# Conditioned projection and gated FFN in float32 on one core: the FFN's products in the Strassen scheme, down at the end

## What was changed

Gate and up are regarded as one product of a 2 x 2 block matrix (gate and up by the two halves of the input features) with another (the halves of the input features by the two halves of the tokens), and down as one of (two halves of the output features by even and odd chunks) with (even and odd chunks by the two halves of the tokens). Each is made with seven block products in place of eight, in Winograd's form of the Strassen scheme. Sums of token blocks (T1 to T4) and of weight blocks (S1 to S4) are formed in float32 ahead of the split, and results shared by several outputs are copied or added between PSUM banks. Two of the seven products of gate/up (p1 and p2, which give the gate of the first tokens) are run for all chunks in among the projection of the second batches, and their results are kept in SBUF. The other five run chunk by chunk after it, 6 matmuls each. The activations of all chunks stay in SBUF, and down runs last: seven products over five pairs of chunks (15 matmuls for each of two output blocks), and the eleventh chunk in the ordinary way (24 matmuls). Each weight is loaded once, but the gate weights' blocks twice. The sign and mask work of the projection is as before, save that subtracting the coefficient moves from ScalarE to GpSimd, and the low part of the folded matrix is made by VectorE alone.

```diff
+            def weight_sums(c):
+                r = s_raw[c % 2]
+                pool.wait_ge(s_raw_in[c % 2], 16 * (c // 2 + 1))
+                nc.gpsimd.tensor_tensor(r[:, 4, :, :], r[:, 2, :, :], r[:, 3, :, :], ALU.add).then_inc(s_s, 1)
+                nc.gpsimd.tensor_tensor(r[:, 6, :, :], r[:, 0, :, :], r[:, 2, :, :], ALU.subtract).then_inc(s_s, 1)
+                pool.wait_ge(s_s, 4 * c + 1)
+                nc.gpsimd.tensor_tensor(r[:, 5, :, :], r[:, 4, :, :], r[:, 0, :, :], ALU.subtract).then_inc(s_s, 1)
+                pool.wait_ge(s_s, 4 * c + 3)
+                nc.gpsimd.tensor_tensor(r[:, 7, :, :], r[:, 1, :, :], r[:, 5, :, :], ALU.subtract).then_inc(s_s, 1)
...
+            def t_high(b):
+                a.wait_ge(s_t, 4 * (b - BH + 1))
+                nc.scalar.copy(ft_hi[:, :, :, tokens(b)], t_raw[:, :, :, :]).then_inc(s_thi, 1)
+            def seed(c):
+                if c == 0:
+                    a.wait_ge(s_silu_a, 8)
+                elif c == 1:
+                    a.wait_ge(s_silu_a, C)
+                else:
+                    a.wait_ge(s_silu_b, c - 1)
+                a.wait_ge(s_p1c, c + 1)
+                nc.scalar.copy(b_ps[c % 2][:, :], act[:, c, 1, :]).then_inc(s_seed, 1)
+            def weights_hi(c):
+                a.wait_ge(s_s, 4 * c + 4)
+                if c < 2:
+                    a.wait_ge(s_h, B)
+                else:
+                    a.wait_ge(s_p3, c - 1)
+                nc.scalar.copy(w5_hi[:, c % 2, :, :, :], s_raw[c % 2][:, 3:8, :, :]).then_inc(s_shi, 1)
...
+            def gate_b(c):
+                a.wait_ge(s_p3, c + 1)
+                a.wait_ge(s_act_b, c)
+                nc.scalar.activation(silu_b[:, :], b_ps[c % 2][:, :], ACT.Silu).then_inc(s_silu_b, 1)
...
+            for b in range(BH + 1, B):
+                c = 2 * (b - BH) + 1
+                split_x(b)
+                gate_hi(c + 1)
+                keep_p1(c)
+                take_hT(b - 1)
+                silu_a(c - 1)
+                m_high(b, 0)
+                keep_p1(c + 1)
+                gate_hi(c + 2)
+                t_high(b - 1)
+                silu_a(c)
+                m_high(b, 1)
...
+            for c in range(C):
+                if c > 0:
+                    gate_b(c - 1)
+                if c + 1 < C:
+                    seed(c + 1)
+                take_u2(c)
+                if 2 <= c + 1 < C:
+                    weights_hi(c + 1)
+                if c >= 1 and c % 2 == 1:
+                    af0_hi(c // 2)
+                take_u4(c)
...
+            def form_hi(n, source):
+                nc.scalar.copy(af_hi[n % 2][:, :, :], source).then_inc(s_afhi, 1)
+            def dform_hi(n, source):
+                nc.scalar.copy(df_hi[n % 2][:, :, :, :], source).then_inc(s_dfhi, 1)
...
+            def t_sums(b):
+                n = 4 * (b - BH)
+                b11, b21 = raw_a[:, 0:2, tokens(b)], raw_a[:, 2:4, tokens(b)]
+                v.wait_ge(s_hTraw, b + 1)
+                nc.vector.tensor_tensor(t_raw[:, T3, :, :], t_raw[:, B22, :, :], t_raw[:, T1, :, :],
+                                        ALU.subtract).then_inc(s_t, 1)
+                v.wait_ge(s_t, n + 1)
+                nc.vector.tensor_tensor(t_raw[:, T1, :, :], t_raw[:, T1, :, :], b11, ALU.subtract).then_inc(s_t, 1)
+                v.wait_ge(s_t, n + 2)
+                nc.vector.tensor_tensor(t_raw[:, T2, :, :], t_raw[:, B22, :, :], t_raw[:, T1, :, :],
+                                        ALU.subtract).then_inc(s_t, 1)
+                v.wait_ge(s_t, n + 3)
+                nc.vector.tensor_tensor(t_raw[:, T4, :, :], b21, t_raw[:, T2, :, :], ALU.subtract).then_inc(s_t, 1)
+            def t_low(b):
+                v.wait_ge(s_thi, b - BH + 1)
+                nc.vector.tensor_tensor(ft_lo[:, :, :, tokens(b)], t_raw[:, :, :, :],
+                                        ft_hi[:, :, :, tokens(b)].bitcast(f32), ALU.subtract).then_inc(s_tlo, 1)
+            def weights_lo(c):
+                v.wait_ge(s_shi, c + 1)
+                nc.vector.tensor_tensor(w5_lo[:, c % 2, :, :, :], s_raw[c % 2][:, 3:8, :, :],
+                                        w5_hi[:, c % 2, :, :, :].bitcast(f32), ALU.subtract).then_inc(s_slo, 1)
+            def up_a(c):
+                v.wait_ge(s_u2, c + 1)
+                v.wait_ge(s_p7, c + 1)
+                if c >= 2:
+                    v.wait_ge(s_act_a, c - 1)
+                else:
+                    v.wait_ge(s_hsb, B)
+                nc.vector.tensor_tensor(c_ps[c % 2][:, :], e_ps[c % 2][:, :], u2[:, :], ALU.add).then_inc(s_cu, 1)
+            def up_b(c):
+                v.wait_ge(s_u4, c + 1)
+                v.wait_ge(s_act_b, c)
+                nc.vector.tensor_tensor(c22[:, :], e_ps[c % 2][:, :], u4[:, :], ALU.add).then_inc(s_c22, 1)
+            def act_a(c):
+                v.wait_ge(s_p4, c + 1)
+                nc.vector.tensor_tensor(act[:, c, 0, :], c_ps[c % 2][:, :], act[:, c, 0, :],
+                                        ALU.mult).then_inc(s_act_a, 1)
+            def act_b(c):
+                v.wait_ge(s_silu_b, c + 1)
+                v.wait_ge(s_c22, c + 1)
+                nc.vector.tensor_tensor(act[:, c, 1, :], silu_b[:, :], c22[:, :], ALU.mult).then_inc(s_act_b, 1)
+            def af0_low_t1(n):
+                v.wait_ge(s_af0hi, n + 1)
+                nc.vector.tensor_tensor(af_lo[0][:, n, :], act[:, 2 * n, 0, :], af_hi[0][:, n, :].bitcast(f32),
+                                        ALU.subtract).then_inc(s_af0lo, 1)
+                v.wait_ge(s_af0lo, n + 1)
+                nc.vector.tensor_tensor(act[:, 2 * n, 0, :], act[:, 2 * n, 1, :], act[:, 2 * n, 0, :],
+                                        ALU.subtract).then_inc(s_t13, 1)
...
+            for b in range(BH + 1, B):
+                c = 2 * (b - BH) + 1
+                make_m(b, 0)
+                split_x(b)
+                gate_lo(c + 1)
+                evacuate_h(b - 1)
+                make_m(b, 1)
+                t_sums(b - 1)
+                m_low(b, 0)
+                gate_lo(c + 2)
+                t_low(b - 1)
+                m_low(b, 1)
+            gate_lo(10)
+            evacuate_h(7)
+            t_sums(7)
+            weights_lo(0)
+            t_low(7)
+            weights_lo(1)
+            for c in range(C):
+                if c > 0:
+                    act_b(c - 1)
+                if c >= 2 and c % 2 == 0:
+                    af0_low_t1(c // 2 - 1)
+                    t3(c // 2 - 1)
+                up_a(c)
+                if 2 <= c + 1 < C:
+                    weights_lo(c + 1)
+                if c == C - 2:
+                    v.wait_ge(s_dfhi, 1)
+                    nc.vector.tensor_tensor(df_lo[0][:, :, :, :], d_quad(0, 0), df_hi[0][:, :, :, :].bitcast(f32),
+                                            ALU.subtract).then_inc(s_dflo, 1)
+                up_b(c)
+                act_a(c)
...
+            def form_lo(n, source):
+                v.wait_ge(s_afhi, n)
+                nc.vector.tensor_tensor(af_lo[n % 2][:, :, :], source, af_hi[n % 2][:, :, :].bitcast(f32),
+                                        ALU.subtract).then_inc(s_aflo, 1)
+            def dform_lo(n, source):
+                v.wait_ge(s_dfhi, n + 1)
+                nc.vector.tensor_tensor(df_lo[n % 2][:, :, :, :], source, df_hi[n % 2][:, :, :, :].bitcast(f32),
+                                        ALU.subtract).then_inc(s_dflo, 1)
...
+            dform_lo(1, d_quad(1, 0))
+            form_lo(1, pairs(act, 1, 0))
+            v.wait_ge(s_ldhi, 1)
+            nc.vector.tensor_tensor(ld_lo[:, :, :], d_raw[:, LAST, :, :], ld_hi[:, :, :].bitcast(f32),
+                                    ALU.subtract).then_inc(s_ldlo, 1)
+            v.wait_ge(s_t13, 2 * NP)
+            nc.vector.tensor_tensor(t2[:, :, :], pairs(act, 1, 1), pairs(act, 0, 0), ALU.subtract).then_inc(s_t24, 1)
+            v.wait_ge(s_lahi, 1)
+            nc.vector.tensor_tensor(la_lo[:, :, :], act[:, LAST, :, :], la_hi[:, :, :].bitcast(f32),
+                                    ALU.subtract).then_inc(s_lalo, 1)
+            dform_lo(2, d_quad(0, 0))
+            form_lo(2, t2[:, :, :])
+            for i in range(2):
+                output(1 + i, d_a, i, i, 0)
+            dform_lo(3, d_quad(0, 1))
+            form_lo(3, pairs(act, 0, 1))
+            v.wait_ge(s_aflo, 2)
+            v.wait_ge(s_afhi, 2)
+            nc.vector.tensor_tensor(t2[:, :, :], pairs(act, 1, 0), t2[:, :, :], ALU.subtract).then_inc(s_t24, 1)
+            dform_lo(4, ds1[:, :, :, :])
+            form_lo(4, pairs(act, 0, 0))
+            for i in range(2):
+                v.wait_ge(s_q, 7 + i)
+                v.wait_ge(s_du2, i + 1)
+                v.wait_ge(s_act_a, C)
+                nc.vector.tensor_tensor(d_c[i][:, :], d_e[i][:, :], du2[:, i, :], ALU.add).then_inc(s_dcu, 1)
+            dform_lo(5, d_quad(1, 1))
+            form_lo(5, t2[:, :, :])
+            for i in range(2):
```

(164 more changed lines are left out.)

765 lines of the change are left out of this document (387 added, 378 removed).

## The computation

```python
# x (8, 128, 512), cond_W (512, 512), mask (8, 512, 512) of int32, W_gate and W_up (1376, 512), W_down (512, 1376)
h = x @ cond_W.T + b + coeff[:, None, None] * (x @ (2 * mask - 1))      # per batch
y = (silu(h @ W_gate.T) * (h @ W_up.T)) @ W_down.T
return x + y
```

## The kernel as it stood

| what | value |
| --- | --- |
| time, median of 3 runs | 230.91 us (229.9 to 231.65) |
| span of the profiled execution | 228.9 us |
| granted TensorE clock, mean | 0.993 |
| PE busy | 219.8 us (96%), 1008 matmuls |
| weight loads of PE busy | 181.6 us (79%) |
| DVE busy | 121.0 us (53%) |
| ACT busy | 76.2 us (33%) |
| POOL busy | 104.7 us (46%) |
| read from HBM | 29.10 MB |

### Its profile

One profiled execution on the slowest core, in us unless ns is written; L12 is line 12 of the kernel. 1 busy time (PEld: TensorE's weight loads), 2 busy tenths in 40 slices (PEclk: granted clock), 3 DMA queues, 4 the chain that ended last, 5 costly groups with the idle time before them and its releaser, 6 DMA issues.

```text
span 228.9 us, 2951 instructions
## 1 busy us (share of the span) xinstructions
PE 219.8 (96%) x1008; PEld 181.6 (79%) x1008; DVE 121.0 (53%) x123; ACT 76.2 (33%) x104; POOL 104.7 (46%) x61
## 2 busy tenths in 40 slices
PE   6699999799999999999999999999999999999994
PEld 4488889688888888888787888888888888888882
DVE  1546742945466576777756451646336525624334
ACT  4412313546454563563322223313212321321210
POOL 2231840743934934934956011766257337536200
PEclk9799999999999999999999999999999999999999
DMA  4999956055246246341060029143421430310004
GB/s 136 350 359 419 351 183 222 3 183 185 92 145 220 93 147 215 96 140 46 9 238 30 0 83 330 17 147 117 137 81 57 137 135 6 134 46 0 3 0 183
DMA packets 14889, 31.33 MB, mean 137 GB/s; under 512 B 1440, under 2 KB 5536, under 8 KB 14880
## 3 DMA queue, kind: packets, MB, share of 16 engines
q1 hardware_dynamic: 14880, 31.20, 40.2%
HBM read 29.10 MB, written 2.10 MB: 136 GB/s over the span
## 4 chain that ended last, share of the span: by engine, by line
PE 76%; DVE 9%; issue 5%; ACT 4%; DMA 2%; POOL 2%; SPq 1%; DVEq 0%; ACTq 0%; POOLq 0%
PE bank L543 14%; PE bank L535 14%; PE bank L539 14%; PE y_ps L563 7%; PE y_ps L564 6%; PE y_ps L550 6%; DVE act_hi L409 3%; DMA w<-w_dram 2%; DVE mask L377 2%; PE bank L498 2%; PE bank L497 2%; PE bank L513 2%; PE bank L511 2%; PE bank L512 2%; DVE act L407 2%
## 5 line engine op out<-in xcount | busy, mean ns | idle before, releaser
L227 POOL TENSOR_TENSOR gu_lo<-gu_raw,gu_hi 128x1024 fp32r<-128x1024 f32 x22 | 54.8, 2491 | 62.9 <-ACT gu_hi L289 62.9
L407 DVE TENSOR_TENSOR act<-silu,bank 128x512 f32<-128x512 f32 x22 | 15.1, 687 | 74.3 <-ACT silu L299 74.3
L543 PE MATMUL bank<-hT_hi,gu_lo 128*128 128x512 f32 (+1 forms) x192 | 48.0, 372 | 0.2 <-POOL gu_lo L227 0.2
L535 PE MATMUL bank<-hT_hi,gu_hi 128*128 128x512 f32 (+1 forms) x192 | 48.0, 372 | 0.0
L539 PE MATMUL bank<-hT_lo,gu_hi 128*128 128x512 f32 (+1 forms) x192 | 47.9, 371 | 0.0
L411 DVE TENSOR_TENSOR act_lo<-act,act_hi 128x512 fp32r<-128x512 f32 x22 | 44.9, 2042 | 0.8
L232 POOL TENSOR_TENSOR d_lo<-d_raw,d_hi 128x512 fp32r<-128x512 f32 x22 | 34.5, 1571 | 19.7 <-ACT d_hi L293 19.7
L543 PEld LDWEIGHTS bank<-hT_hi,gu_lo 128*128 128x128 f32 x192 | 34.4, 188 | 6.8 <-POOL gu_lo L227 0.7
L535 PEld LDWEIGHTS bank<-hT_hi,gu_hi 128*128 128x128 f32 x192 | 34.6, 188 | 6.4
L539 PEld LDWEIGHTS bank<-hT_lo,gu_hi 128*128 128x128 f32 x192 | 34.4, 188 | 6.2
L563 PE MATMUL y_ps<-act_lo,d_hi 128*128 128x512 f32 x88 | 34.3, 390 | 1.5 <-DVE act_lo L411 1.5
(11 more groups left out here) (65 smaller groups left out, 167.1 us busy)
## 6 DMA issues: line engine op xcount, KB each, us to landing
gu_raw<-gate_up_dram SPq DMA_DIRECT2D x22, 512.0 KB, 4.0
mask<-mask_dram SPq DMA_DIRECT2D x16, 512.0 KB, 6.0
d_raw<-down_dram SPq DMA_DIRECT2D x22, 256.0 KB, 2.6
xT<-xT_dram SPq DMA_DIRECT2D x8, 256.0 KB, 8.1
yT_dram<-y_sb SPq DMA_DIRECT2D x8, 256.0 KB, 2.3
w<-w_dram SPq DMA_DIRECT2D x4, 256.0 KB, 5.7
bias<-b_dram SPq DMA_DIRECT2D x1, 256.0 KB, 9.0
coeff<-coeff_dram SPq DMA_DIRECT2D x1, 4.0 KB, 8.6
```

The lines of the kernel that those rows point to most:

```text
L227: nc.gpsimd.tensor_tensor(gu_lo[:, r, :, :], gu_raw[:, r, :, :], gu_hi[:, r, :, :].bitcast(f32), ALU.subtract).then_inc(s_gulo, 1)
L407: nc.vector.tensor_tensor(act[:, :], silu[:, :], up_ps[r][:, :], ALU.mult).then_inc(s_act, 1)
L535: nc.tensor.matmul(out, gu_hi[:, r, k, at], hT_hi[:, k, tokens], start=(k == 0), stop=False)
L543: last = nc.tensor.matmul(out, gu_lo[:, r, k, at], hT_hi[:, k, tokens], start=False, stop=(k == KT - 1))
```

## Expected

TensorE was taken to bound the kernel: 204 us by it alone, plus 11 (projection), 2 (turn), 4.5 (five products) and 4 (down) gave 225.5 us of span, about 226 us of time, between 214 and 237.

## Measured

Run time went up by 1.9%.

The kernel became slower: 235.88 us (median, 234.62 to 238.71) against 230.61 us, a ratio of 1.0187 (95% interval 1.0126 to 1.0249). The prediction was 226 us, and the time lies inside its range, near the upper end, but on the other side. Medians are taken over all executions and ratios over the fast ones alone, so a ratio is not the quotient of two medians, and where a small difference of medians and the ratios disagree, the ratios decide.

The account below looks back on a forecast made before the run.

Parts of the forecast that it names:

- The matmuls saved: Gate/up and down: 96 fewer matmuls at 0.227 us each take 21.8 us off the path.
- The short pieces at the start: Pieces of 256 tokens fall from 96 to 24, each bounded by its 0.19 us weight load; 3 us gain counted.
- The projection: Batches 4 to 7 take 12 us each against 9.1 of matmuls: 10 to 12 us lost, 2 more at the turn.
- The five products: Chunks of 30 matmuls, 6.8 us, take 7.2 us with VectorE's work and waits: 4 to 5 us lost.
- That VectorE and GpSimd hold each other back: On SBUF, a GpSimd operation holds back a VectorE one until it ends; 0.69 us of work took 2.78.
- its stronger form: VectorE and GpSimd never overlap: gate/up loses 13 us, the projection 19, time about 242 us; slower given 0.23.
- Down: 234 matmuls take 53 us, VectorE about 44, but forms of products 2, 4 and 6 come late: 4 us lost.

## Review

### Why the prediction was wrong

It forecast 226 us, 2% faster, and the kernel took 235.9 us, 2% slower than before.

**The main cause.** The seven products do save their matmuls, 96 at 0.227 us or 21.8 us. But the changed kernel's span is 234.5 us where the span before less these 21.8 us is 207.1 us, because the work that the scheme adds stands on VectorE and GpSimd (and in the projection on ScalarE) in an order that TensorE has to wait for. The largest share is in the five products and at their turn to down: there the ten chunks behind the first took 78.2 us for 68.0 us of matmuls. With GpSimd's sums all but left out they took 70.2 us and the time was 226.8 us, 9.1 us less. With these out, VectorE's sum that one of the five products (p4) waits for put ahead of the work that prepares down, and VectorE lightened in the projection, the ten chunks took exactly 68.0 us, and the time was 221.0 us, under the kernel before's 231.5 us. So the loss is not in the matmuls of the scheme, but mostly in these waits. Both of these kernels leave out work and don't compute the reference's output; of the two edits that kept all of the work, the better one (VectorE's order) gave 233.4 us, still 0.7% behind the kernel before (interval 0.2 to 1.3%).

The steps, taken one by one: the start came out 8.4 us worse than counted and the five products with their turn 7.6 us; the projection with its turn came out 1.5 us better and down 2.6 us, and the 3 us that the kernel before loses behind its start, which the sum carried along, fell away. Together that is the 9 us between the 225.5 us of span that were added up and the 234.5 us measured. (With 1 to 2 us between span and time, which is how the forecast put it, 225.5 us of span are 226.5 to 227.5 us of time and not 226.)

**The matmuls saved: right.** 21.8 us were counted. The pace stayed at 0.227 us a matmul: with the three edits above, the 300 matmuls of the ten chunks took 68.0 us.

**The short pieces at the start: wrong.** The step said that a matmul of 256 tokens cannot pass faster than its weight load of 0.19 us, and that fewer of them give back 3 us. They cost next to nothing: the chain of waits of the kernel before shows four of them in 0.47 us, 0.12 us each, half of a full one.

```profile
27.09 0.47 PE bank L535 x4
27.57 0.47 PE bank L539 x4
28.04 0.48 PE bank L543 x4
```

As the two traces suggest, they had been useful: 12 or 24 short matmuls filled the time in which the transposed tokens were copied and split. In the changed kernel 6 stand in each of these places, and TensorE waits (matmuls of TensorE only; start us, us, and in brackets what it had waited for):

```profile
32.29 0.40 PE L753 MATMUL q<-fa_hi,g_lo 128*128 128x256 f32 x2
32.92 0.63 PE L807 MATMUL q<-ident,h_sb 128*128 128x128 f32 x4 [0.24 <-issue]
35.53 0.57 PE L753 MATMUL q<-fa_hi,g_hi 128*128 128x256 f32 x2 [1.98 <-DVE fa_lo L535]
35.90 0.63 PE L753 MATMUL q<-fa_lo,g_hi 128*128 128x256 f32 x2
36.33 0.63 PE L753 MATMUL q<-fa_hi,g_lo 128*128 128x256 f32 x2
```

Behind that wait of 2.0 us a pair starts 0.43 us after the one before it, in place of 0.24 us: the clock had fallen. With a gap of 1.5 us ahead of it and these slow matmuls the start lost 5.4 us, read from the two traces; no run isolated it. Together with the 3 us counted as a gain, this step is 8.4 us out.

**The projection: right in size, in part by luck.** Counted were 10 to 12 us lost and 2 us at the turn; 9.2 and 2.3 us were measured. It is in part luck: a batch took 11.5 us (12 were counted), but TensorE's own share is 8.6 us (36 matmuls and four short transposes) and not the 9.1 us that were counted, and the last batch lost only 0.5 us. VectorE is busy 11.3 of 11.6 us of a batch. Taking 8.5 us of work off VectorE there gave only 2.8 us, and putting one of ScalarE's copies, which TensorE waited 4.8 us for, ahead of a silu gave nothing. With both, and a further reordering, the first two batches still took 11.0 us. So VectorE's work was a limit in part, ScalarE's queue seems to be another right behind it, and what holds the last 2.4 us a batch is not shown.

**The five products: mis-sized, by about 8 us.** The step counted 7.2 us a chunk, 4 to 5 us in all; 86.9 us for 74.8 us of matmuls is 12.1 us. It averaged VectorE over even and odd chunks. VectorE is far from full there (busy 43.8 of 59.2 us in eight chunks), but it works in order: in every second chunk three operations that no one needs yet (L611, L614, L620) stood ahead of the one that the product p4 waits for (L592), which cost 1.2 us each time, 4.8 us over four such chunks:

```profile
106.88 0.68 DVE L611 TENSOR_TENSOR af_lo<-act,af_hi 128x512 fp32r<-128x512 f32 x1
107.60 1.11 DVE L614 TENSOR_TENSOR act<-act 128x512 f32<-128x512 f32 x1
108.81 1.04 DVE L620 TENSOR_TENSOR act<-act 128x512 f32<-128x512 f32 x1
109.78 0.69 DVE L592 TENSOR_TENSOR q<-q,u 128x512 f32<-128x512 f32 x1
```

Putting that one first made all of these chunks 6.80 us long. About 0.7 us of each 1.2 us is GpSimd's part, which lengthens these operations: without its sums these chunks took 7.2 to 7.4 us in place of 8.0, with the order as it was. The step also left out the turn to down. GpSimd's sums of the down weights take 3 us each and VectorE's operations wait them out:

```profile
159.77 3.30 POOL L295 TENSOR_TENSOR d_raw<-d_raw 128x1280 f32<-128x1280 f32 x1
...
161.27 3.14 DVE L582 TENSOR_TENSOR w_lo<-s_raw,w_hi 128x1280 fp32r<-128x1280 f32 x1
...
165.96 2.96 POOL L298 TENSOR_TENSOR d_raw<-ds,d_raw 128x1280 f32<-128x1280 f32 x1 [2.89 <-DVE df_lo L687]
...
166.94 2.52 DVE L607 TENSOR_TENSOR act<-silu_b,c 128x512 f32<-128x512 f32 x1
...
170.10 0.69 DVE L614 TENSOR_TENSOR act<-act 128x512 f32<-128x512 f32 x1
```

There the eleventh chunk took 12.2 us for 6.8. Not all of this is waiting for data: TensorE stood still for 3.5 us, and the matmuls behind it ran at about half the pace:

```profile
172.25 1.21 PE L753 MATMUL q<-ft_hi,w_hi 128*128 128x512 f32 x2 [3.52 <-DVE q L592]
173.26 1.05 PE L753 MATMUL q<-ft_lo,w_hi 128*128 128x512 f32 x2
174.11 1.05 PE L753 MATMUL q<-ft_hi,w_lo 128*128 128x512 f32 x2
174.97 0.97 PE L753 MATMUL q<-ft_hi,w_hi 128*128 128x512 f32 x2
175.78 0.63 PE L753 MATMUL q<-ft_lo,w_hi 128*128 128x512 f32 x2
```

Two matmuls start every 0.85 us and then every 0.46. The same happened at the head of the five products, behind the wait of 2.3 us: the first chunk took 8.7 us, at a granted clock of 0.80 over the stretch, which is a mix of the levels 1.2 and 2.4 GHz; in two other runs it took 7.1 us at full clock. The clock doesn't fall behind each gap: with VectorE lightened in the projection the same gap of 2.3 us was followed by matmuls at full pace, and a gap of 1.9 us further on by matmuls at about half the pace. The prediction had no term for the clock. By the Trainium skill (TensorE: Matmul & The Clock Gate, section "Part 1: The HAM clock gate"), "the default state is throttled, and activity releases the throttle"; the traces agree so far as the slow matmuls stand right behind gaps, and with GpSimd's sums left out the gap of 3.5 us and the slow stretch at the turn to down were gone together.

**That VectorE and GpSimd hold each other back: right, and too small.** The step took it from the kernel before (0.69 us of work took 2.78), and its stronger form was named as the way to the other side, with 8 us a chunk throughout and 14 us a batch. It came otherwise: 7.4 us a chunk on average over eight chunks, 12.2 us at one place, and 11.5 us a batch. By the Trainium skill (SBUF — State Buffer, section "SBUF: two separate sides") the pair of ports that the two engines share is an exclusive lock that an instruction keeps to its end; it binds an operation of VectorE with two SBUF inputs against one of GpSimd that reads SBUF. The trace agrees for GpSimd's tensor-tensor operations: beside them such operations took 3.14 and 2.52 us in place of 1.48 and 0.69, while those with an input in PSUM kept their 0.68 us. It does not agree for GpSimd's subtraction of a per-partition value, which also reads SBUF: beside it a VectorE subtraction with two SBUF inputs took its 0.68 us.

**Down: counted too high.** 4 us were counted, 1.4 us were lost against the runs without GpSimd's sums. VectorE is busy 43.6 us of 55 there, and TensorE 53.3 us.

### What to carry to other kernels

When a scheme trades matmuls for elementwise work, cost that work by engine and in the order of its queue, not by its average over a stage. A wait of 1.2 us came back in each second chunk here with VectorE at 74% load, as an operation that no one needs yet stood in front of the one that TensorE waits for. Operations of VectorE on two SBUF inputs are to be counted behind GpSimd's tensor-tensor operations wherever both run (0.69 us became 3.3 us), above all where a new stage prepares its data in the last steps of the old one. A gap in TensorE's work can also slow the matmuls behind it: behind a gap of 2.3 us a chunk took 8.7 us in four of the runs and in the changed kernel, and 7.1 us in one. And work that looks like overhead, such as short matmuls at the start, may be what covers a latency: look at what runs in its place.

### What the runs showed of the hardware that had not been expected

- Matmuls with a moving side of 256 columns pass at 0.12 us each, though each one's weight load is shown with 0.19 us; the recorded loads overlap, and their length is no bound on the pace.
- GpSimd's subtraction of a per-partition value (128x1024, float32, output and input in SBUF) took 2.84 us each where two of them ran undisturbed in 5.68 us, while its operation that turns the int32 mask into signs on as many elements took 1.05 us. It did not hold VectorE to its end: beside it, a VectorE subtraction with both inputs in SBUF took its 0.68 us. Another one, of 128x256, took 1.23 us beside it and 0.42 us without it, and GpSimd's own operations took 3.3 to 3.6 us beside VectorE's work. The timeline of the changed kernel:

```profile
28.85 5.68 POOL L256 TENSOR_SCALAR w_minus_c<-w,neg_c 128x1024 f32<-128x1024 f32 x2 [0.80 <-DVE two_c L645]
...
32.74 0.68 DVE L530 TENSOR_TENSOR xb_lo<-xT,xb_hi 128x512 fp32r<-128x512 f32 x1
```
